# State-space scan with mixture of experts on one core: B, C and gate rows kept in several DRAM copies and read by parts of the partitions

### What does this kernel compute?

```
xn   = layernorm(x)
dt   = soft_clamp(softplus(xn @ Wdt.T + bdt), 0.001, 0.1, 0.5)
B, C = xn @ WB.T, xn @ WC.T                       # 16 values each per token
dA   = exp(soft_clamp(dt * A, -8, 8, 0.5))        # per feature d and state n
h_t  = dA_t * h_(t-1) + dt_t * B_t * xn_t         # state (128, 16), scaled down if its norm exceeds 20
y_t  = sum_n h_t[:, n] * C_t[n] + Dp * xn_t
combine = weights of the 8 chosen of 64 experts   # sigmoid scores, 4 of 8 groups, normalised, * 2.5
routed  = sum_e combine[:, e] * (relu(xn @ up_e)^2 @ down_e)      # 64 inner columns per expert
shared  = relu(xn @ sup)^2 @ sdown                                # 256 inner columns
out  = x + y + routed + shared
```

### What does the change do?

- `bc_dram` is laid out per chunk and copy: 4 copies of (16 states, B row and C row side by side, 512), each copy followed by 4 KB of padding. B and C of a state are thus 4 KB in one piece, and the two loads per state become four, each for 32 partitions (`[32, 2, 512]`) from its own copy. `b_rows` and `c_rows` become halves of one tile `bc_rows`, with one semaphore per buffer; both consumers wait for all four loads.
- `gate_dram` is laid out per chunk with 2 copies, with the even experts first and then the odd ones, so that the two rows of a load are 4 KB in one piece. The two gate loads per state become four, each for 32 partitions from one of the two copies. To get that order of experts, the multiplication that makes `cc` (L795 before) reads its inputs with a stride of two.
- The stores to `bc_dram` (two DMAs of four copies) and `gate_dram` (one DMA of two copies) are issued by ScalarE right behind the activation that makes the data, after a wait for that activation. SP only waits for the stores to have landed: for B and C at the start of the chunk, for the gates ahead of the first gate load.
- The load of B for state n now stands behind SP's wait for `yacc_done` too, as that of C did.

```diff
+    COPIES = 4
+    GCOPIES = 1 if COPIES == 1 else 2
+    PAD = 1024
...
-    bc_dram = nc.dram_tensor("bc_dram", (2 * N, T), F32).ap()
-    gate_dram = nc.dram_tensor("gate_dram", (E, T), F32).ap()
-    gate_pairs = gate_dram.rearrange("(s h) t -> h s t", h=2)
+    bc_dram = nc.dram_tensor("bc_dram", (NCH, COPIES, N * 2 * CT + PAD), F32).ap()
+    gate_dram = nc.dram_tensor("gate_dram", (NCH, GCOPIES, E * CT + PAD), F32).ap()
+
+    def bc_rows_of(c):
+        return bc_dram[c][:, 0:N * 2 * CT].rearrange("r (n w t) -> r n w t", n=N, w=2)
+
+    def gate_rows_of(c):
+        return gate_dram[c][:, 0:E * CT].rearrange("r (e t) -> r e t", e=E)
...
-        b_rows, c_rows = sb("b_rows", [P, BUFS, CT]), sb("c_rows", [P, BUFS, CT])
+        bc_rows = sb("bc_rows", [P, BUFS, 2, CT])
+        b_rows, c_rows = bc_rows[:, :, 0, :], bc_rows[:, :, 1, :]
...
             def rows(c, n, first):
                 j = n % BUFS
                 if n == 0:
-                    sp.wait_ge(bc_ready, c + 1)
-                    alone(sp)
-                    sp.dma_start(bc_dram[:, sl(c)], bc_all[:, sl(c)]).then_inc(bc_stored, 16)
-                    sp.wait_ge(bc_stored, 16 * (c + 1))
+                    sp.wait_ge(bc_stored, 32 * (c + 1))
                     alone(sp)
                 if not first or n >= BUFS:
                     sp.wait_ge(scan_done, c * N + n - BUFS + 1)
-                alone(sp)
-                sp.dma_start(b_rows[:, j, :], bc_dram[n:n + 1, sl(c)].broadcast_to([P, CT])).then_inc(b_loaded[j], 16)
                 if n == BUFS:
                     sp.wait_ge(ym_done, c * N + 1)
                 elif not first or n > BUFS:
                     sp.wait_ge(yacc_done, c * (N - 1) + n - BUFS + (1 if n < BUFS else 0))
                 alone(sp)
-                sp.dma_start(c_rows[:, j, :], bc_dram[N + n:N + n + 1, sl(c)].broadcast_to([P, CT])).then_inc(c_loaded[j], 16)
-
-            def gates_out(c):
-                sp.wait_ge(gate_ready, c + 1)
-                alone(sp)
-                sp.dma_start(gate_dram[:, sl(c)], gate[:, :]).then_inc(gate_stored, 16)
-                sp.wait_ge(gate_stored, 16 * (c + 1))
-                alone(sp)
+                for r in range(COPIES):
+                    part = slice(r * P // COPIES, (r + 1) * P // COPIES)
+                    sp.dma_start(bc_rows[part, j, :, :], bc_rows_of(c)[r:r + 1, n].broadcast_to([P // COPIES, 2, CT])
+                                 ).then_inc(b_loaded[j], 16)

             def gates_in(c, i):
                 k = c * (PAIRS // 2) + i
                 j = k % SBUFS
+                if i == 0:
+                    sp.wait_ge(gate_stored, 16 * (c + 1))
+                    alone(sp)
                 wait(sp, gated_done, 2 * (k - SBUFS + 1))
                 for half in range(2):
-                    sp.dma_start(gate_rows[half * I:(half + 1) * I, j, :, :],
-                                 gate_pairs[half:half + 1, 2 * i:2 * i + 2, sl(c)].broadcast_to([I, 2, CT])
-                                 ).then_inc(g_loaded[j], 16)
+                    for r in range(GCOPIES):
+                        part = slice(half * I + r * I // GCOPIES, half * I + (r + 1) * I // GCOPIES)
+                        row = half * PAIRS + 2 * i
+                        sp.dma_start(gate_rows[part, j, :, :],
+                                     gate_rows_of(c)[r:r + 1, row:row + 2].broadcast_to([I // GCOPIES, 2, CT])
+                                     ).then_inc(g_loaded[j], 16)
...
                     if n == 1:
-                        gates_out(c)
                         gates_in(c, 0)
...
                     a.activation(bc_all[:, sl(pc)], M[0:2 * N, :], ACT.Copy).then_inc(bc_ready, 1)
+                    act_e.wait_ge(bc_ready, pc + 1)
+                    alone(act_e)
+                    for w in range(2):
+                        act_e.dma_start(bc_rows_of(pc)[:, :, w, :].rearrange("r n t -> n r t"),
+                                        bc_all[w * N:(w + 1) * N, sl(pc)].unsqueeze(1).broadcast_to([N, COPIES, CT])
+                                        ).then_inc(bc_stored, 16)
...
                     a.activation(gate[:, :], M[0:E, :], ACT.Copy).then_inc(gate_ready, 1)
+                    act_e.wait_ge(gate_ready, pc + 1)
+                    alone(act_e)
+                    act_e.dma_start(gate_rows_of(pc).rearrange("r e t -> e r t"),
+                                    gate[:, :].unsqueeze(1).broadcast_to([E, GCOPIES, CT])).then_inc(gate_stored, 16)
...
-                    ch.then(v.tensor_tensor(cc[:, :, :], picked[:, :, :], root[:, :, :], ALU.mult))
+                    ch.then(v.tensor_tensor(cc[:, :, :].rearrange("p k (h s) -> p k s h", h=2),
+                                            picked[:, :, :].rearrange("p k (s h) -> p k s h", h=2),
+                                            root[:, :, :].rearrange("p k (s h) -> p k s h", h=2), ALU.mult))
```

More of the change, by code:

```diff
@@ L207, in layer_program @@
         b_loaded = [sem(f"b_loaded{j}") for j in range(BUFS)]
-        c_loaded = [sem(f"c_loaded{j}") for j in range(BUFS)]
         ot_ready, ot_done, res_ready, gmax_done = (
@@ L806, in mul @@
                 if slot % 2 == 0:
-                    dve.wait_ge(g_loaded[k // 2 % SBUFS], 32 * (k // 2 // SBUFS + 1))
+                    dve.wait_ge(g_loaded[k // 2 % SBUFS], 32 * GCOPIES * (k // 2 // SBUFS + 1))
                 dve.wait_ge(up_done, c * SLOTS + slot + 1)
@@ L815, in ymul @@
                 dve.wait_ge(scan_done, c * N + n + 1)
-                dve.wait_ge(c_loaded[n % BUFS], 16 * (c * (N // BUFS) + n // BUFS + 1))
+                dve.wait_ge(b_loaded[n % BUFS], 16 * COPIES * (c * (N // BUFS) + n // BUFS + 1))
                 if n == 0:
@@ L852, in chunk @@
                         b = b_rows[:, n % BUFS, :]
-                        dve.wait_ge(b_loaded[n % BUFS], 16 * (c * (N // BUFS) + n // BUFS + 1))
+                        dve.wait_ge(b_loaded[n % BUFS], 16 * COPIES * (c * (N // BUFS) + n // BUFS + 1))
                         v.tensor_tensor(b, dtx_all[:, sl(c)], b, ALU.mult).then_inc(db_done, 1)
```

### What did one profiled run look like?

How to read it: one execution, slowest core, us unless ns; L and a number is a source line. 1 busy time by engine, 2 the same in 40 slices (tenths; PEclk the granted TensorE clock), 3 DMA queues, 4 the chain that set the end, 5 groups by cost and what they waited for, 6 DMA issues and landing times.

```text
span 799.3 us, 8104 instructions
## 1 busy us (share of the span) xinstructions
PE 596.2 (75%) x1690; PEld 294.4 (37%) x1690; DVE 604.5 (76%) x1179; ACT 485.9 (61%) x939; POOL 298.8 (37%) x218
## 2 busy tenths in 40 slices
PE   3167778877697876867777867887769777696886
PEld 1133334433353433433333433433334333343443
DVE  4556697857977699766996769776797669965785
ACT  4544756648574776647665575755857477564564
POOL 2334244324444333432343324523444433342333
PEclk9979899988999989997999989999899999997999
DMA  9588976799768996789867997699976999678992
GB/s 213 107 163 169 222 206 152 169 167 266 191 140 171 214 242 178 157 165 231 225 169 145 171 264 199 149 174 170 256 207 148 152 218 244 174 138 169 259 262 59
DMA packets 102321, 149.34 MB, mean 187 GB/s; under 512 B 17952, under 2 KB 34944, under 8 KB 102272
## 3 DMA queue, kind: packets, MB, share of 16 engines
q1 hardware_dynamic: 101552, 148.66, 82.9%
q10 hardware_dynamic: 720, 0.17, 0.1%
HBM read 143.03 MB, written 5.77 MB: 186 GB/s over the span
## 4 chain that ended last, share of the span: by engine, by line
DMA 41%; DVE 18%; issue 14%; SPq 11%; ACT 9%; PE 6%; POOL 1%; DVEq 0%; POOLq 0%; ACTq 0%
DMA gate_rows<-gate_dram 32%; SPq L345 7%; DMA gate_dram<-gate 6%; DVE relu L810 5%; DMA bc_dram<-bc_all 2%; DVE c_rows L820 2%; PE DN L1003 2%; SPq L331 2%; SPq L325 1%; DVE masked L703 1%; ACT L553 1%; PE U L954 1%; DVE t2c L739 1%; POOL yacc L468 1%; ACT hsq L602 1%
## 5 line engine op out<-in xcount | busy, mean ns | idle before, releaser
L468 POOL TENSOR_TENSOR yacc<-yacc,c_rows 128x512 f32<-128x512 f32 x120 | 197.2, 1644 | 381.8 <-DVE c_rows L820 381.8
L616 ACT ACTIVATE act<-relu 128x512 f32<-128x512 f32 x256 | 160.9, 628 | 270.3 <-DVE relu L810 260.9
L1003 PE MATMUL DN<-act,down 128*128 128x512 f32 x512 | 282.4, 635 | 0.0
L810 DVE SCALAR_TENSOR_TENSOR relu<-U,gate_rows 128x512 f32<-128x512 f32 x256 | 173.7, 678 | 135.3 <-DMA gate_rows<-gate_dram 131.5
L954 PE MATMUL U<-x_hi,up_hi 128*128 128x512 f32 x256 | 144.2, 563 | 131.3 <-DVE relu L810 130.7
L954 PEld LDWEIGHTS U<-x_hi,up_hi 128*128 128x128 f32 x256 | 51.5, 201 | 247.8 <-DVE relu L810 224.8
L862 DVE TENSOR_TENSOR_SCAN DC<-DC,carry,b_rows 128x512 f32<-128x512 f32 x96 | 122.9, 1280 | 23.3 <-ACT DC L593 18.1
L1003 PEld LDWEIGHTS DN<-act,down 128*128 128x128 f32 x512 | 103.7, 203 | 25.5 <-issue 0.2
L955 PE MATMUL U<-x_lo,up_hi 128*128 128x512 f32 x256 | 108.5, 424 | 0.0
L956 PE MATMUL U<-x_hi,up_lo 128*128 128x512 f32 x256 | 107.7, 421 | 0.0
L854 DVE TENSOR_TENSOR b_rows<-dtx_all,b_rows 128x512 f32<-128x512 f32 x128 | 96.1, 751 | 0.0
(11 more groups left out here) (124 smaller groups left out, 533.0 us busy)
## 6 DMA issues: line engine op xcount, KB each, us to landing
gate_rows<-gate_dram SPq DMA_DIRECT2D x256, 256.0 KB, 9.2
b_rows<-bc_dram SPq DMA_DIRECT2D x128, 256.0 KB, 8.9
c_rows<-bc_dram SPq DMA_DIRECT2D x128, 256.0 KB, 8.9
xs<-in_L_attn_x SPq DMA_DIRECT2D x8, 256.0 KB, 5.8
down<-in_L_ffn_down_w SPq DMA_DIRECT2D x4, 512.0 KB, 7.3
xr<-in_L_attn_x SPq DMA_DIRECT2D x8, 256.0 KB, 6.0
rest_kept_dram<-rest SPq DMA_DIRECT2D x8, 256.0 KB, 8.6
out<-res SPq DMA_DIRECT2D x8, 256.0 KB, 7.4
```

Source lines behind the costliest of these rows:

```text
L468: g.tensor_tensor(yacc[:, :], yacc[:, :], c_rows[:, n % BUFS, :], ALU.add).then_inc(yacc_done, 1)
L616: a.activation(act_at(slot), relu[:, slot % 2, :], ACT.Square).then_inc(sq_done, 1)
L810: v.scalar_tensor_tensor(out=relu[:, slot % 2, :], in0=U[slot % 2][:, :], scalar=0.0, in1=gate_rows[:, k // 2 % SBUFS, slot % 2, :], op0=A ...
L1003: mm(DN[:, par(c)], w, act_at(slot), start=slot == 0, stop=slot == SLOTS - 1).then_inc(down_done, 1)
```

### How fast was the old version?

| | us |
|---|---|
| median of 3 runs | 801.61 (797.53 to 803.5) |
| the profiled execution | 801.14 |
| its span, first to last instruction | 799.3 |
| VectorE busy | 604.5 |
| TensorE busy (pipelined, an upper reading) | 596.2 |
| ScalarE busy | 485.9 |
| GpSimd busy | 298.8 |
| row loads (B, C, gates) | 512 DMAs of 256 KB |

### What happened to the run time?

Run time went down by 10.6%.

The changed kernel takes 716.66 us (median of 4 runs, 716.61 to 717.71) against 802.56 us before: a ratio of 0.8944 with a 95% interval of 0.8903 to 0.8984. The profiled execution took 716.61 us with a span of 714.6 us. The forecast was 730 us.

The account below looks back on a forecast made before the run. VectorE was taken to be held by waits for gate rows at chunk boundaries and in the bursts after them. 801.1 - 21 - 57 + 8 = 731 us, forecast as 730; range 675 to 805, the forecast's own 705 to 770.

Parts of the forecast that it names:

- What bounds the kernel: VectorE sets the pace and gate loads stop it: 131.5 us of waits, at chunk boundaries and in bursts.
- Part 1: Chunk boundary, first gated relu waiting: gate store on ScalarE starts loads earlier; -21 us (-10 to -33).
- the first relu of a chunk waiting 2 us: Sign in the profile afterwards, at each chunk's start, that the forecast was right.
- Part 2: Burst, the seven gate loads after a chunk's first: copies and 4 KB pieces raise 169 to 207 GB/s; -57 us.
- Part 3: SP's queue: 8 issues per state instead of 4, 0.4 us each, 3.2 us a state, hidden below 4.48; 0.
- Part 4: ScalarE: store issues and waits delay its activations, +1 us per chunk, +8 us in all (+3 to +30).
- Part 5: Small things: B's load waiting for GpSimd, strided `cc` multiplication, 2.6 MB more stores; 0 (to +3).
- A: Rival: copies and larger pieces free the loads wholly, 245 GB/s or above; 691 us; chance 0.25.
- B: Rival: loads to 32 partitions share a way into SBUF, 173 GB/s, 879 us; chance 0.11; mild form 780 us.
- the late windows: 20 us after each burst: same mix of loads at 237 to 253 GB/s, half the bytes gate loads.
- C: Rival: copies do nothing, burst stays at 169 GB/s, 788 us; 770 to 800 us had 0.14, shared with mild B.
- D: Rival: SP becomes the bound, 0.8 us per issue, 102 us per chunk, 850 us; chance 0.05.

Follow-up runs that it names:

- the dense kernel: Kernel before with only its DRAM layout changed: B and C rows side by side, a chunk's gate rows 2 KB apart; 715.14 us, ratio 0.8841.

### Why the prediction came out

**What bounds the kernel: right.** The gate waits, in boundary and burst, were what the change removed, and they set the sum. That the loads could do far better than 169 GB/s was right as well.

**Part 1, the boundary, -21 us: the size holds, the cause only by half.** The 33.2 us of gate waits there are gone and 15.6 us of waits for ScalarE stand in their place, a net of -18 us. But the step reads the gain as the stores', and with the stores back on SyncE nothing measurable is lost. Fast loads alone close the boundary to where ScalarE is late next: the dense kernel, with its stores on SyncE, has the same 15.6 us. So it is luck that the term fits. The prediction named the gate load as what is late next; it is the square of the relu. The sign "the first relu of a chunk waiting 2 us" came true in the number (2.04 us) for that other reason.

**Part 2, the burst, -57 us: the term that was mis-sized, on a wrong mechanism.** It is -86 us: of 90.3 us of waits 4.1 are left, where 33 were forecast. I took the middle of 169 and 245 GB/s because I thought that engines reading the same row hold each other up unless they have drifted apart, and that four copies ease this in part. No run shows engines that drift apart, and the 177 GB/s that the thought rested on the earlier trace rows were not of B and C rows alone: the gate store was in flight from 224.12 to 230.29 us. The runs show instead that rows at multiples of 8 KB are slow when all partitions read them, and that the dense layout, which the step did not look at, lifts this for all that VectorE asks for outside the last chunk. Both ends of the bound came from the trace and held the truth: VectorE's demand, 1.049 MB in 4.48 us, is 234 GB/s, and the changed kernel's loads alone give 237. The upper end, no burst wait left, was the right value.

**Part 3, SP's issues: right.** 0.43 to 0.45 us against 0.4 taken, hidden.

**Part 4, ScalarE, +8 us: right in size, by luck.** The scan's waits for ScalarE rose by 7.6 us, but not through the store issues: the dense kernel, whose stores are on SyncE, has 25.0 + 14.2 = 39.2 us of them against 40.1. Of the rise, 3.7 us are 0.5 us at each boundary and 2.8 us longer waits behind the table loads, and the dense kernel has both. The Exp behind the B and C store is held for 1.48 us on ScalarE, as forecast, and the scan that needs it (342.16 us) doesn't wait:

```profile
339.42 1.33 ACTq L575 DMA_DIRECT2D bc_dram<-bc_all  x2
340.80 0.58 ACT L607 ACTIVATE DC<-DC 128x512 f32<-128x512 f32 x1 [1.48 <-issue]
...
342.16 1.28 DVE L878 TENSOR_TENSOR_SCAN DC<-DC,carry,bc_rows 128x512 f32<-128x512 f32 x1
```

**Part 5.** The multiplication for `cc` takes 1.24 us on the mean of eight instead of 1.06, 1.4 us in all: within the bound. VectorE never waits for B or C.

**The sum.** The forecast lies 13 us above the measurement. The burst gave 29 us more than the sum had, and 11.6 us of small waits and of VectorE's own work, which the sum had not, took part of it back. So the total is nearer than its largest term.

**The rivals.** A had the right size for the burst (almost no wait left) and gave 691 us; 716.7 lies between it and the forecast, because A took 25 us at the boundary, where 18 came, had none of the 11.6 us of small terms, and no waits left in the last chunk. B's mechanism exists and did not bind: with a full queue, 4 KB pieces to 32 partitions move 233 to 237 GB/s against 408 to 128. By the rule quoted there from the Trainium skill ("SBUF — State Buffer", "Door 1: The DMA port swizzle"), half of the ports should give about half of the rate; the trace agrees, 233 / 408 = 0.57. B missed deciding by little: 234 GB/s are asked for, and the changed kernel's loads gave 237 alone and 253 in the last chunk. My argument against B, the late windows, was no argument, for those windows carry whole B and C loads too. C was right that the copies do nothing and wrong that nothing else would. D did not happen (by its own terms, 7 us in each of 8 chunks, it would have been 857 us and not 850).

**What is left open.** Why rows a multiple of 8 KB apart behave as one. The Trainium skill, "DMA: Bandwidth & Descriptors", section "Latency and other measured facts", tells of copies with each partition on a row of its own that fall from 207 GB/s at a row pitch of 512 KiB to 164 at 2 MiB and 103 at 4 MiB, gives 4 KiB of padding as the cure, and calls the aliasing of memory channels an inference. The runs here show the like from 8 KB on, for rows that all partitions read; but partitions that each read a row of their own, 64 KB apart, moved 388 GB/s. So it is not the distance alone, and the traces don't show where the requests meet. Nor do they show why the mix of the kernel before moves 160 GB/s in its early states, less than either of its kinds alone (170 and 236), and 267 in the second half of them, when rows 16 KB apart, read in turn, stay slow through a whole stage (158).

### What carries over to other kernels?

Where many partitions read one DRAM row, look at the distance between the rows that are in flight together: at multiples of 8 KB the loads ran at 157 to 176 GB/s, dense or with 2 KB of padding at 366 and more. With the rows dense, neither copies nor longer pieces nor cuts were needed; longer pieces helped at a distance of 16 KB (170 to 334 GB/s), and copies were not tried there. When two stretches with the same mix of loads move at different rates, replay the loads alone before believing in drift or contention. A term that comes out at its forecast size isn't confirmed until a run without its cause lacks it: two of the terms here stayed when the stores went back to SyncE. Price two cures of one wait together: the stores were worth 33 us alone and nothing beside the layout.

### What did the runs show of the hardware?

- A load of 2 KB repeated over 128 partitions: 157 GB/s from one and the same row, 170 from rows 16 KB apart, 385 from rows in neighbouring pairs, 388 when each partition has its own.
- With the rows 16 KB apart, 4 KB pieces move 334 GB/s; dense ones 408, and 8 KB pieces 424.
- 4 KB pieces to 32 partitions move 233 GB/s, to 64 partitions 251, to 128 partitions 408, in full queues from one issuer.
